# Reordering the opening of a fused convolution, attention and pair-update kernel, and spreading the score units of its last convolution steps over all 27 turns

## What was changed

- `share`: the units of steps 29 to 31 are spread over turns 4 to 26 as in all other steps, where before they ended with turn 20. The number of units is the same.
- Opening, elementwise engines: the elu of chunks 0 and 1 comes ahead of the split of the first weights, and chunks 2 to 4 behind it; GpSimd writes the low parts of chunks 0 and 1 ahead of the second half of its masks. The first convolution's output of chunks 0 and 1 is moved out of PSUM ahead of the folding of the small weights.
- Opening, TensorE: before step 0 it waits for the split of the two convolution weights alone; the wait for the rest of the set-up is at turn 21 of step 0.
- The transpose of chunk 5 no longer waits for the first convolution's output of chunk 2.

```diff
 def share(s, u):
-    first, end = 4, 2 * TAPS + 3 if s < NG <= s + 3 else STEPS
+    first, end = 4, STEPS
...
             def transpose_x(g):
                 pe.wait_ge(x_loaded[g % 4], 16 * (g // 4 + 1))
-                if g > 4:
+                if g > 5:
                     pe.wait_ge(S["c1_ready"], g - 2)
...
                 if g == 0:
                     transpose_x(4)
-            pe.wait_ge(pool_set, POOL_SET)
-            pe.wait_ge(act_set, ACT_SET)
-            pe.wait_ge(dve_set, DVE_SET)
+            pe.wait_ge(act_set, 2)
+            pe.wait_ge(dve_set, 2)
             for s in range(NG + 2):
...
+                    if s == 0 and u == 21:
+                        pe.wait_ge(pool_set, POOL_SET)
+                        pe.wait_ge(act_set, ACT_SET)
+                        pe.wait_ge(dve_set, DVE_SET)
                     if u == 21 and s < NG:
                         project_values(s)
...
+            elu_exp(0)
+            elu_exp(1)
+            act.wait_ge(S["pads"], PADS)
+            elu_high(0)
             act.wait_ge(w1_loaded, 16)
             a(w1h[:], stage1, ACT.Copy).then_inc(act_set, 1)
-            act.wait_ge(S["pads"], PADS)
-            for g in range(6):
-                if g < 5:
-                    elu_exp(g)
-                if g >= 1:
-                    elu_high(g - 1)
+            elu_high(1)
+            for g in range(2, 5):
+                elu_exp(g)
+                elu_high(g)
             act.wait_ge(w2_loaded, 16)
             a(w2h[:], stage2, ACT.Copy).then_inc(act_set, 1)
+            act.wait_ge(w_loaded, W_LOADS)
+            for g in range(2):
+                c1_high(g)
             act.wait_ge(dve_set, DVE_FOLDED)
...
             act.wait_ge(dve_set, DVE_SET)
-            for g in range(2):
-                c1_high(g)
...
+            elu_min(0)
+            elu_min(1)
+            elu(0)
+            elu(1)
             dve.wait_ge(act_set, 1)
             tt(w1l[:], stage1, w1h[:].bitcast(F32), ALU.subtract).then_inc(dve_set, 1)
-            for g in range(6):
-                if g < 5:
-                    elu_min(g)
-                if g >= 1:
-                    elu(g - 1)
+            for g in range(2, 5):
+                elu_min(g)
+                elu(g)
             dve.wait_ge(act_set, 2)
             tt(w2l[:], stage2, w2h[:].bitcast(F32), ALU.subtract).then_inc(dve_set, 1)
             dve.wait_ge(w_loaded, W_LOADS)
+            for g in range(2):
+                c1_low(g)
             dve.wait_ge(pool_set, POOL_SET)
...
             dve.wait_ge(dve_set, DVE_SET)
-            for g in range(2):
-                c1_low(g)
...
+            gp.wait_ge(S["pads"], PADS)
+            for g in range(2):
+                elu_low(g)
             hold()
             link(ms(vaug[:, :, DV:DV + 1], 1.0))
...
-            gp.wait_ge(S["pads"], PADS)
-            for g in range(5):
+            for g in range(2, 5):
                 elu_low(g)
```

More of the change, by code:

```diff
@@ L1401, in _, with elu_at, elu_low @@
             link(ms(vaug[:], 0.0))
+            def elu_at(g):
+                return {2: th[:, :], 3: ah[:, :], 4: c3[:, :]}.get(g, ebuf[:, g % 2, :]) if g < 5 else ebuf[:, g % 2, :]
+            def elu_low(g):
+                gp.wait_ge(S["xeh_ready"], g + 1)
+                tt(image(xel, g), rows(elu_at(g)), image(xeh, g).bitcast(F32), ALU.subtract).then_inc(S["xe_ready"], 1)
+            gp.wait_ge(S["pads"], PADS)
+            for g in range(2):
+                elu_low(g)
             hold()
```

## The computation

```python
c1 = conv_same(elu(x), W1, b1)                    # 128 -> 128 channels
c2 = conv_same(c1, W2, b2)                        # 128 -> 256 channels
a, b = split(c2, 2, axis=-1)
c3 = a * sigmoid(b)
f = c3.reshape(B, N, C)                           # N = 4096
q, k, v = f @ Wq + bq, f @ Wk + bk, f @ Wv + bv   # 4, 4 and 16 columns
dot = einsum('bnd,bmd->bnm', q, k) / scale
dot = dot - (1.0 - mask) * 1e10                   # mask: strictly lower triangle
e = exp(dot - max(dot, axis=-1)) * mask
atten = einsum('bnm,bmd->bnd', e / (sum(e, axis=-1) + 1e-10), v)
x = x + c3 + tile(atten, (1, 1, 8)) @ W3 + b3
```

## Where the time went without the edit

| what | value |
|---|---|
| median of three runs | 2716.72 us |
| profiled execution, its own time | 2718.72 us |
| its span in the profile | 2717.0 us |
| TensorE matmul busy | 2607.2 us (96%) |
| VectorE busy | 1354.9 us (50%) |
| ScalarE busy | 1232.3 us (45%) |
| GpSimd busy | 550.2 us (20%) |

### One profiled run, no edit

How to read it: one execution, slowest core, us unless ns; L and a number is a source line. 1 busy time by engine, 2 the same in 40 slices (tenths; PEclk the granted TensorE clock), 3 DMA queues, 4 the chain that set the end, 5 groups by cost and what they waited for, 6 DMA issues and landing times. The chain is left out here.

```text
span 2717.0 us, 34162 instructions
## 1 busy us (share of the span) xinstructions
PE 2607.2 (96%) x13220; PEld 1879.2 (69%) x13224; DVE 1354.9 (50%) x2147; ACT 1232.3 (45%) x2022; POOL 550.2 (20%) x567
## 2 busy tenths in 40 slices
PE   7999999999999999878999999999999999999998
PEld 5765556655665556434888778778888887887886
DVE  3355534564456624555255575564442646646623
ACT  2234443344333442344455555554555555555543
POOL 2111001000110010001112452442121234434311
PEclk9999999999999999877999999999999999999999
DMA  3000000000000000300000000001010000000001
GB/s 85 24 27 13 24 23 25 24 12 24 24 24 20 8 16 16 78 4 12 1 1 1 1 1 1 1 16 47 16 47 1 1 1 1 1 1 16 16 1 32
DMA packets 91006, 46.74 MB, mean 17 GB/s; under 512 B 5088, under 2 KB 90848, under 8 KB 90848
## 3 DMA queue, kind: packets, MB, share of 16 engines
q1 hardware_dynamic: 90848, 44.56, 5.9%
HBM read 27.78 MB, written 16.78 MB: 16 GB/s over the span
## 5 line engine op out<-in xcount | busy, mean ns | idle before, releaser
L1350 DVE TENSOR_TENSOR pg<-pexp,pg 128x1024 fp32r<-128x1024 f32 x256 | 321.8, 1257 | 580.3 <-ACT pg L937 580.3
L1100 DVE TENSOR_REDUCE mpart<-psum 128x2 f32<-128x1024 f32 (+1 forms) x288 | 335.7, 1166 | 371.8 <-PE psum L554 293.6
L897 ACT ACTIVATE prob<-psum 128x1024 f32<-128x1024 f32 (+1 forms) x288 | 282.3, 983 | 433.4 <-PE psum L586 301.1
L937 ACT ACTIVATE pg<-pexp 128x1024 fp32r<-128x1024 f32 x256 | 271.5, 1061 | 369.2 <-PE psum L449 367.4
L447 PE MATMUL psum<-pg,t_planes 128*128 128x512 f32 x1024 | 414.5, 405 | 2.4 <-DVE stash L1165 2.4
L448 PE MATMUL psum<-pg,t_planes 128*128 128x512 f32 x1024 | 404.7, 395 | 0.0
L449 PE MATMUL psum<-pg,t_planes 128*128 128x512 f32 x1024 | 404.3, 395 | 0.0
L927 ACT ACTIVATE pexp<-psum 128x1024 f32<-128x1024 f32 x192 | 196.3, 1022 | 202.5 <-PE psum L449 201.0
L447 PE MATMUL psum<-planes,w2h 128*128 128x512 f32 x576 | 263.0, 457 | 7.9 <-DVE planes L1073 4.4
L1460 POOL COPY kept<-pexp 128x512 f32<-128x512 f32 x192 | 114.3, 615 | 741.0 <-ACT pexp L927 741.0
L447 PE MATMUL psum<-xn_planes 128*128 128x512 f32 x640 | 257.6, 403 | 0.0
(11 more groups left out here) (223 smaller groups left out, 4220.0 us busy)
## 6 DMA issues: line engine op xcount, KB each, us to landing
xin<-in_x SPq DMA_DIRECT2D x32, 256.0 KB, 3.2
obuf<-in_x SPq DMA_DIRECT2D x32, 256.0 KB, 2.8
after_layer<-obuf SPq DMA_DIRECT2D x32, 256.0 KB, 2.2
xt_a<-after_layer SPq DMA_DIRECT2D x4, 1024.0 KB, 7.9
xt_b<-after_layer SPq DMA_DIRECT2D x4, 1024.0 KB, 10.0
out_x<-xt_a SPq DMA_DIRECT2D x16, 256.0 KB, 2.9
out_x<-xt_b SPq DMA_DIRECT2D x16, 256.0 KB, 2.9
prob<-in_L_conv_W SPq DMA_DIRECT2D x1, 1152.0 KB, 8.1
```

The costliest lines, as they stand in the source:

```text
L897: a(prob[:, e % 4, :, w0:], psum[:, exp_bank(g, i):exp_bank(g, i) + 2, w0:], ACT.Exp).then_inc(S["exp_done"], 1)
L937: a(Ph[:, n % 2], pexp[:, n % 2], ACT.Copy).then_inc(S["ph_ready"], 1)
L1100: red(mpart[:, 2 * tp:2 * tp + 2, kc], psum[:, bank:bank + 2, 0:width], AX.X, ALU.max).then_inc(S["s_drained"], 1)
L1350: tt(Pl[:, n % 2], pexp[:, n % 2], Ph[:, n % 2].bitcast(F32), ALU.subtract).then_inc(S["pl_ready"], 1)
```

## Timing with the edit

Faster: a run takes 0.5% less time than it did.

The changed kernel takes 2703.86 us (median of six runs, 2698.28 to 2704.58) against 2716.47 us before (six runs): 12.6 us less, ratio 0.995 with a 95% interval of 0.994 to 0.996.

The account below looks back on a forecast made before the run. The prediction took TensorE to bound the kernel, its idle time being what counts. From 2716.7 us it took 10 us for the opening and 4 us for the late steps: about 2702.5 us, range 2696 to 2710.

Parts of the forecast that it names:

- the opening: From the kernel's start to step 0: TensorE's idle waits shrink or go, about 10 us gained.
- the late steps: Steps 29 to 31: units spread evenly fill the projection's wait, given 4 us net over three steps.
- Both mechanisms: Opening: TensorE's two idle waits shrink or go; steps 29 to 31: evenly spread units fill the projection's wait.
- The first convolution: Opening: with elu of chunks 0 and 1 first, it begins near 11.3 instead of 16 us, 4.7 us gained.
- That 11.3 us: Opening: start of the first convolution, after VectorE's split ends about 10.7 us and the second low part a little past 11.
- The 4.4 us in front of step 0: TensorE's wait before step 0 goes, as moving chunks 0 and 1 out no longer waits for the folding.
- about 1 us more: At the start of step 0: TensorE running on without a gap saves about 1 us more, by estimate.
- The deferred set-up: Opening: set-up put off to later has the second convolution's taps to hide behind; no size of its own.
- Its rival: Late steps: some five units each run bare at 1.8 us, 12 us lost, 2719 us; chance of slower 0.02.

## Afterwards

### Why the prediction was right

The forecast was 2702.5 us with a range of 2696 to 2710; 2703.86 us was measured, 12.6 us less than before. Of the forecast 14 us, 10 were put on the opening and 4 on the late steps. The main cause is the opening: with the new opening and the old spread of the units the kernel took 2706.31 us, 10.7 us less than before. Both mechanisms were right, but the terms were not all sized right, and that they add up so well is in part luck.

- **The first convolution was said to begin at 11.3 instead of 16 us, 4.7 us.** It began at 11.47 instead of 16.05 us. With only the elu of chunks 0 and 1 put ahead of the split of the first weights (the early elu) the kernel took 2713.05 us, 4.0 us less; the 4.4 us wait in front of step 0 stayed whole in that kernel. The 4.7 us were read from one execution. In the three traces with the old order the first convolution begins at 14.76, 15.66 and 16.05 us, mean 15.5, mainly because the first weights arrive at different times. This is ScalarE's copy of them (start, duration, idle before), first in the kernel before, then in the kernel with nothing new but the spread, whose opening is the same:

```profile
8.12 1.16 ACT L982 ACTIVATE w1h<-obuf 128x1152 fp32r<-128x1152 f32 x1 [6.05 <-DMA obuf<-in_L_conv_W]
6.82 1.16 ACT L982 ACTIVATE w1h<-obuf 128x1152 fp32r<-128x1152 f32 x1 [4.75 <-DMA obuf<-in_L_conv_W]
```

  In the four traces with the early elu the first convolution begins at 11.47 to 11.68 us, mean 11.6: 3.9 us between the means, close to the 4.0 us measured.

- **That 11.3 us came so close is in part luck.** The split of the first weights was said to end at 10.7 us and the low part of chunk 1 just past 11. The split ended at 10.28 us. The low part, which takes 1.2 us elsewhere, took 1.95 us beside the split and ended at 11.32 us; begun at 9.37 us, it would by this estimate have ended near 10.6.
- **The 4.4 us in front of step 0 were said to go, and about 1 us more by coming out of no gap.** Both happened. With the output of chunks 0 and 1 moved out ahead of the folding, the wait for the rest of the set-up put to turn 21, and the transpose of chunk 5 freed of its wait, but nothing else new (the late set-up), the kernel took 2711.04 us, 6.6 us less. From its first tap to its value projection step 0 takes 17.6, 18.8 and 19.0 us in the three traces with the gap and 16.2 us in the three that stand nowhere in it. So the slow stretch behind the gap costs 1.3 to 2.7 us, mean 2.2, where about 1 us was forecast. With the gap's 4.4 us that is the 6.6 us measured.
- **The deferred set-up was said to hide behind the taps.** True, but the prediction did not see on what it hangs: the transpose of chunk 5 stands in turn 3 of step 0 and used to wait for an output of chunk 2, which is now written behind the folding and ends at 39.40 us in the trace of after, where TensorE makes the transpose at 35.19. With that wait kept and all else new the kernel took 2707.72 us, 3.9 us more. The dropped wait is no small addition; by these medians it carries more than half of the late set-up's 6.6 us.
- **The late steps were said to give 4 us net.** The 4 us were set without a sum. The mechanism shows: with the new spread alone the waits for the queries, 3.5 us, are gone, and those for the row maxima grow by 3.8 us. The size is less sure. The new spread alone took 2713.51 us, 3.5 us less than before, with an interval that just takes in no gain; on top of the new opening it is 2.5 us (2706.31 to 2703.86 us, two sets of runs). TensorE's idle time between the value projection of step 28 and the maxima of step 32 falls by 3.5 us, from 17.2 us in the mean of four traces to 13.7 in the mean of three:

| new against the kernel before | spread | idle, us | busy, us | granted clock |
|---|---|---|---|---|
| nothing | old | 16.8 | 110.5 | 0.91 |
| whole opening | old | 17.4 | 108.2 | 0.93 |
| early elu | old | 17.4 | 108.0 | 0.93 |
| late set-up | old | 17.4 | 108.2 | 0.93 |
| spread | new | 14.3 | 109.4 | 0.91 |
| all but the freed transpose | new | 13.2 | 107.7 | 0.93 |
| all | new | 13.7 | 105.2 | 0.95 |

- **Its rival, 12 us lost on units without taps beside them, was wrong in size and not in kind.** The waits for row maxima did grow, from 6.8 to 10.6 us with the spread alone: 3.8 us. The prediction had put 0.8 us on each of fifteen bare units; the trace has ten such waits with either spread, and the dearest went from 1.3 to 2.5 us.

The 8 us that the late steps seem to earn in the trace of after must not be read as the spread's. That execution was the shortest of six, 5 us under the next, and 5.2 of the 8 us are busy time at another granted clock. By the table busy time differs by 2.5 us among traces of the old spread and by some 4 us among those of the new, while the two means, 108.7 and 107.4 us, are 1.3 us apart. By these means most of the 5.2 us belongs to this execution. Whether some of it is the spread's, since a wait can bring the lower clock behind it, as the gap in front of step 0 did, three traces do not show.

What stays open: whether the spread's share is nearer to 2 or to 4 us; measured alone, its interval reaches from 4.6 us gained to 0.3 us lost.

### What to carry to other kernels

An opening has several waits in a row on the bounding engine; take each one's releaser from the trace and put the work that ends it first on the releasing engine, ahead of all that is needed later. When set-up work is moved behind the start of the main loop, look for every wait in the first turns that hangs on what is now late, else the gap only moves a few microseconds on. A size read from one trace carries that execution's accidents, here 1.3 us in the arrival of the first weights. And before a gain in a trace is put down to a schedule, separate busy from idle time on the bounding engine. Idle time is what the schedule sets directly. Busy time at another granted clock may belong to that execution (up to some 4 us here between traces of the same spread) or follow a wait that the schedule took away (1.3 to 2.7 us behind the gap in front of step 0); only several traces of each schedule tell the two apart.

### What the runs showed of the hardware

**GpSimd and VectorE in each other's way.** In every kernel with the early elu (the elu of chunks 0 and 1 ahead of the split of the first weights) the low part of chunk 1 on GpSimd overlaps VectorE's split of the first weights, and it takes 1.95 us (9.37 to 11.32 us in the trace of after), where the low parts of chunks 0, 2 and 3 in the same trace take 1.18 to 1.20 us. It ends 1.04 us behind the end of that split (8.81 + 1.47 = 10.28 us), nearly as if it had run only then, and TensorE begins right behind it, at 11.47 us. The four traces agree to 0.01 us (1.04 or 1.05 us). So some 0.8 us of the opening are still lost to the overlap, by an estimate from 1.95 less 1.2 us. The Trainium skill's page "SBUF — State Buffer", section "SBUF: two separate sides", says that the two engines share a port pair that one instruction holds alone for its whole length when a VectorE operation with two SBUF inputs meets a GpSimd operation that reads SBUF; this trace agrees, with the 1.95 us, but for 0.15 us that a whole wait would add. Two traces with the old order show it on another pair, a GpSimd mask operation and the same split. With the spread alone the split begins first, at 8.02 us, and the mask operation begun at 8.12 takes 1.52 us where it takes 0.40 elsewhere. With the late set-up alone a mask operation begins first, at 8.46 us, and the split begun at 8.62 takes 1.66 us, against 1.36 in the trace of before. No run here has the early elu with the low part and the split kept apart.

**The clock of the opening differs from run to run.** The first convolution starts with matmuls of 0.63 us, which later take 0.40. In the trace of before the first short one begins 6.1 us behind its start (22.12 us), in that of after 3.9 us behind it (15.41 us). That alone is about 1 us of difference in the opening, by an estimate from 2.1 us more at matmuls that take 0.63 instead of 0.40 us. Kernels that are the same up to there differ too: 3.9, 4.7 and 4.8 us in the three traces of the whole new opening (the whole change, with the wait kept, with the old spread), and 6.1 and 5.6 us in the two of the old one. The Trainium skill's page "TensorE: Matmul & The Clock Gate", section "What's actually happening", says that the clock is throttled by default, that activity releases it, and that the point differs between runs of one kernel; the traces agree with it in that the stretch is 3.9 to 4.8 us long for one and the same opening.

**A granted clock of 1.00 at the very start is not to be trusted.** The same window view gives 1.00 for 16.1 to 21.7 us before and for 11.5 to 15.3 us after, while the matmuls there take 0.63 us. Behind the gap (43.2 to 46.0 us, before) the column says 0.51 and behind the 3.7 us wait of the transpose of chunk 5, in the kernel that keeps it, 0.57, with matmuls of the same 0.63 us: that is the lower of the two levels, 1.2 against 2.4 GHz. Up to the first fall that is recorded, go by the matmul's duration.
